# Permuting and scanning the sorted edges of 84 window groups between the message steps, with two casts of each message split on ScalarE

**Trace summary.** The page is one execution under the profiler, slowest core; times in us unless marked ns, Lnnn a source line. Parts: engine busy times, 40 slices in busy tenths (PEclk is TensorE's granted clock), DMA queues, the critical chain, the costliest instruction groups (busy, mean ns, idle before and its releaser), DMA issues. The chain is left out here.

```text
span 2090.2 us, 39392 instructions
## 1 busy us (share of the span) xinstructions
PE 1021.3 (49%) x13560; PEld 894.3 (43%) x13561; DVE 1451.7 (69%) x3307; ACT 677.8 (32%) x1766; POOL 1103.3 (53%) x1407
## 2 busy tenths in 40 slices
PE   0022545545455453222332324348667667886685
PEld 0011444444344442222332223347566666776575
DVE  2154666666566664445764557779999999989997
ACT  0012555555455552211221112312332332222322
POOL 7556554554555565566756667144444444444440
PEclk9965565766666655565555555668999999779987
DMA  9900233332233232233343324167877877778773
GB/s 272 147 11 11 70 80 80 81 79 77 68 85 80 77 85 65 66 95 102 102 108 84 95 56 111 64 167 194 208 200 202 207 202 202 193 185 202 209 189 78
DMA packets 433692, 255.34 MB, mean 122 GB/s; under 512 B 373693, under 2 KB 381117, under 8 KB 432813
## 3 DMA queue, kind: packets, MB, share of 16 engines
q1 hardware_dynamic: 283198, 144.42, 28.2%
q0 software_dynamic: 46976, 72.79, 13.4%
q10 hardware_dynamic: 103312, 35.54, 6.7%
HBM read 164.15 MB, written 88.42 MB: 121 GB/s over the span
## 5 line engine op out<-in xcount | busy, mean ns | idle before, releaser
L857 POOL DMA_INDIRECT by_win<-rows,idx_win x391 | 385.3, 986 | 342.4 <-DVE idx_win L366 222.0
L851 POOL DMA_INDIRECT xg_all<-in_x_dram,idx_src x391 | 392.2, 1003 | 184.0 <-issue 116.1
L1190 PE MATMUL ps<-ident,h 128*128 128x128 f32 x588 | 148.0, 402 | 495.3 <-ACT hT L1294 259.0
L1190 PEld LDWEIGHTS ps<-ident,h 128*128 128x128 f32 x588 | 101.7, 209 | 517.9 <-issue 340.2
L1408 POOL DMA_DIRECT2D rows<-by_win x98 | 50.8, 519 | 397.8 <-DVE arena L1439 334.6
L1268 ACT ACTIVATE sq<-xc 128x512 f32<-128x512 f32 x147 | 92.4, 629 | 394.3 <-DVE xc L960 293.8
L1413 POOL DMA_DIRECT2D rows<-flag_d x392 | 195.8, 507 | 12.0 <-issue 12.0
L1286 ACT ACTIVATE h<-xc,stat 128x64 f32<-128x64 f32 x784 | 196.3, 333 | 0.0
L1617 ACT ACTIVATE arena<-arena 96x512 bf16<-96x512 f32 x98 | 61.9, 631 | 393.4 <-DVE arena L1475 393.4
L1203 PE MATMUL ps<-wsT,hT 128*128 128x128 f32 x784 | 163.5, 377 | 37.5 <-DVE arena L1010 28.7
L1577 PE MATMUL ps<-arena 96*128 96x64 bf16 x2352 | 90.7, 198 | 181.2 <-DVE arena L1486 181.2
(11 more groups left out here) (199 smaller groups left out, 2486.3 us busy)
## 6 DMA issues: line engine op xcount, KB each, us to landing
rows<-message SPq DMA_DIRECT2D x784, 36.4 KB, 3.5
rows<-flag_d POOLq DMA_DIRECT2D x392, 72.0 KB, 3.8
rows<-s_d SPq DMA_DIRECT2D x98, 256.0 KB
out_dram<-rows ACTq DMA_DIRECT2D x97, 256.0 KB
message<-m_row SPq DMA_DIRECT2D x48, 388.0 KB
arena<-in_x_dram SPq DMA_DIRECT2D x70, 256.0 KB
s_d<-arena SPq DMA_DIRECT2D x70, 256.0 KB
zeros<-slot_d POOLq DMA_DIRECT2D x98, 144.0 KB, 3.7
```

Of the source, the lines that this page charges most:

```text
L851: nc.gpsimd.indirect_dma_start(out=xg[g % RX][:, t % GT, :], out_offset=None, in_=x, in_offset=bass.IndirectOffsetOnAxis(ap=idx_src[:, t:t ...
L857: nc.gpsimd.indirect_dma_start(out=by_win, out_offset=bass.IndirectOffsetOnAxis(ap=idx_win[0:parts, t:t + 1], axis=0), in_=rows[0:parts, t ...
L1190: last = nc.tensor.transpose(hT_of[kind][:, P * k:P * k + P], h[n % 2][:, 2 * k:2 * k + 2, :].rearrange("p a c -> p (a c)"), ident[:, :])
```

**Starting point.**

| | before |
|---|---|
| median of 3 runs | 2069.45 us (2058.22 to 2080.45) |
| profiled execution, its own time | 2092.19 us |
| span of the profile | 2090.2 us |
| DVE busy | 1451.7 us (69%) |
| PE busy | 1021.3 us (49%) |
| ACT busy | 677.8 us (32%) |
| POOL busy | 1103.3 us (53%) |

**Task.**

```python
# layer 0: message passing
h = relu(layernorm(x))
msg = h[src] * edge_weight[:, None]
x = x + segment_sum(msg, dst, N) @ W_neigh + b_neigh + h @ W_self.T

# layer 1: per node statistics of its edges (grouped by src), then an MLP
seg_sum = segment_sum(edge_attr, src, N)
seg_max = segment_max(edge_attr, src, N)      # 0 where a node has no edge
seg_mean = seg_sum / max(count, 1)
h = concat([seg_sum, seg_max, seg_mean, u], axis=1)
x = x + relu(h @ W1 + b1) @ W2 + b2
```

**Modification.** For the first 84 of the 98 window groups (6 of the 7 sorted batches) the permutation, both scans and the product for the mean run beside the message steps, some groups a step, once a batch is sorted. SyncE loads their rows, slots and flags, and stores the three scanned results to a new DRAM table `u_d`; the window stage loads them from there, in place of rows, slots and flags. Of the four operations that split a message, the two casts go from DVE to ACT, and the last one runs one step later. The key matmul of the sort has one PSUM buffer in place of two. The last 14 groups go as before.

```diff
+        u_d = dram("u_d", [WG, P, 3 * 2 * SL])
# SyncE
+                def early_load(g):
+                    b = g % E_RING
+                    if g >= E_RING:
+                        sp.wait_ge(w["pp"], g - E_RING + 1)
+                        sp.wait_ge(w["u"], g - E_RING + 1)
+                    sp.dma_start(e_rows[b][0:SL, :, :], win_rows[:, g * GT:g * GT + GT, :]).then_inc(early_in[b], 16)
+                    sp.dma_start(e_slot[b][0:SL, :], slot_d[g * GT:g * GT + GT, :].rearrange("w s -> (w s)").unsqueeze(0)
+                                 .to_broadcast([SL, GT * SL])).then_inc(early_in[b], 16)
+                    for q in range(4):
+                        two = flag_d[g * HALF + q].rearrange("f h s -> (f h s)")
+                        sp.dma_start(e_flag[b][DE * q:DE * q + DE, :, :].rearrange("p f s -> p (f s)"),
+                                     two.unsqueeze(0).to_broadcast([DE, u_w])).then_inc(early_in[b], 16)
+                def early_store(g):
+                    sp.wait_ge(w["u"], g + 1)
+                    sp.dma_start(u_d[g], e_u[g % RING][:, :, :].rearrange("p f s -> p (f s)")).then_inc(u_out[g % RING], 16)
...
                 for n in range(first_tail, len(steps) + LAG):
+                    if n not in batch_first:
+                        for v in early_of.get(n + 1, ()):
+                            early_load(v)
+                    for v in early_of.get(n - 1, ()):
+                        early_store(v)
+                    if n < len(steps) and steps[n][0] == "edge" and steps[n][1] in SORT_END:
+                        k = SORT_END.index(steps[n][1])
+                        sorted_rows(k)
+                        if k < BATCHES_EARLY:
+                            sp.wait_ge(order_out[k % 2], 64 * (k // 2 + 1))
+                    if n in batch_first:
+                        for v in early_of[n + 1]:
+                            early_load(v)
                     if n >= LAG:
                         store(n - LAG)
# DVE, message stage
-                    high[n] = own.note(nc.vector.tensor_copy(part[:, :, 0, :], value))
...
-                def keep_middle(n):
-                    middle[n] = own.note(nc.vector.tensor_copy(part[:, :, 1, :], rest[:, :, :]))
...
+                def early_perm(g):
+                    nc.vector.tensor_scalar(e_perm[g % 2], e_slot[g % E_RING][0:SL, :], row_n[0:SL, 0:1], None,
+                                            ALU.is_equal).then_inc(w["perm"], 1)
+                def early_scans(k):
...
+                            run = own.note(nc.vector.tensor_tensor_scan(e_u[b][:, 0, :], e_flag[f][:, 0, :], ps[pp_bank_early[b % 2]][:, 0:2 * SL], 0.0,
+                                                                        ALU.mult, ALU.add))
+                            own.note(nc.vector.tensor_tensor_scan(e_u[b][:, 1, :], e_flag[f][:, 1, :], ps[pp_bank_early[b % 2]][:, 0:2 * SL], 0.0,
+                                                                  ALU.min, ALU.max))
+                            nc.vector.tensor_tensor(e_u[b][:, 2, :], e_u[b][:, 0, :], e_flag[f][:, 2, :],
+                                                    ALU.mult).then_inc(w["u"], 1)
...
+                    keep_low(n - LAG - 1)
+                    meanwhile(n, 0)
                     keep(n, LAG)
-                    next(sort, None)
+                    meanwhile(n, 1)
# PE, message stage
                     step(step_of[kind, g])
+                    for v in early_of[step_of[kind, g]]:
+                        early_permute(v)
# ACT, message stage
+                def message_high(n):
+                    nc.scalar.activation(parts_of(m_row[g % 2][:, :, 0:KEY])[:, :, 0, :],
+                                         m_of[g % 2][:, :].rearrange("p (k c) -> p k c", c=D), ACT.Copy).then_inc(w["high"], 1)
+                def message_mid(n):
+                    nc.scalar.activation(parts_of(m_row[g % 2][:, :, 0:KEY])[:, :, 1, :], rest[:, :, :], ACT.Copy).then_inc(w["mid"], 1)
                 def step(n):
+                    message_high(n - LAG)
                     square(n)
...
+                    message_mid(n - LAG)
                     root(n)
# window stage: POOL, DVE, PE
+                    if g < EARLY_U:
+                        pool.dma_start(f_in[b][:, :, :].rearrange("p f s -> p (f s)"), u_d[g]).then_inc(a_loaded[b], 16)
+                        return
...
-                    if g + 1 < WG:
+                    if EARLY_U <= g + 1 < WG:
                         permute(g + 1)
...
-                    if g + 1 < WG:
+                    if EARLY_U <= g + 1 < WG:
                         scans(g + 1)
...
+                    if g < EARLY_U:
+                        f = f_in[g % RING]
+                        pe.wait_ge(a_loaded[g % RING], fed(g))
+                        scanned = (f[:, 0, :], f[:, 1, :], f[:, 2, :])
```

More of the change, by code:

```diff
@@ L650, in graph_layers @@
         r_win, r_dst = ranking("rank_win", "read"), ranking("rank_dst", "done", "h_used", "t_used")
+        RING = 4
+        flat = rows[:, :, :].rearrange("p t c -> p (t c)")
+        w = {n: sem(f"win_{n}") for n in ("bias", "perm", "pp", "u", "z", "hid", "v_ps", "v0", "high",
+                                          "left", "mid", "v", "sel", "pick", "picked", "o_ps", "y")}
+        ch_loaded = [sem(f"win_ch_loaded{b}") for b in range(RING)]
+        a_loaded = [sem(f"win_a_loaded{b}") for b in range(RING)]
+        u_out = [sem(f"u_out{b}") for b in range(RING)]
+        early_in = ch_loaded + [loaded["src"], loaded["edges"]]
+        early_before = [0] * RING + [32, 32]
         hg = {s: sem(f"hist_{s}") for s in ("oh", "used", "rows", "base")}
@@ L669, in graph_layers @@
         SORT_END = [at + 5 for at in SORT_AT]
-        assert EARLY < MG and SORT_END[-1] + 2 < MG
+        assert EARLY < MG and SORT_END[-1] + 2 < MG and SORT_END[-2] + 5 < MG
         def edge_load(eng, tile, source, what):
@@ L675, in edge_load, with early_rows @@
                           source[FT * P:E].rearrange("(p o) -> p o", o=1)).then_inc(loaded[what], 16)
-        k_ps = [ps[6 + b][0:SB, 0:SL] for b in range(2)]
-        z_ps = ps[5][0:SL, 0:SB]
+        k_ps = ps[6][0:SB, 0:SL]
+        z_ps = ps[6][0:SL, P:P + SB]
+        pp_bank_early = (7, 5)
+        E_RING = len(early_in)
+        def early_rows(at, k, c):
+            return flat[:, at:at + k * c].rearrange("p (k c) -> p k c", k=k)
+        PER_BATCH = SB // GT
+        BATCHES_EARLY = NB - 1
+        EARLY_U = BATCHES_EARLY * PER_BATCH
+        ch_before = [16 * 6 * len(range(b, EARLY_U, E_RING)) for b in range(RING)]
+        u_w = 3 * 2 * SL
+        e_width = GT * RE + GT * SL // 2 + u_w
+        e_rows = [early_rows(b * e_width, GT, RE) for b in range(E_RING)]
+        e_slot = [flat[:, b * e_width + GT * RE:b * e_width + GT * RE + GT * SL // 2].bitcast(BF16) for b in range(E_RING)]
+        e_flag = [early_rows(b * e_width + GT * RE + GT * SL // 2, 3, 2 * SL) for b in range(E_RING)]
+        e_u = [early_rows(E_RING * e_width + b * u_w, 3, 2 * SL) for b in range(RING)]
+        e_perm = [flat[0:SL, E_RING * e_width + RING * u_w + b * GT * SL:E_RING * e_width + RING * u_w + (b + 1) * GT * SL]
+                  for b in range(2)]
+        assert E_RING * e_width + RING * u_w + 2 * GT * SL <= NT * RE
+        early_of = {n: [] for n in range(len(steps))}
+        for k in range(BATCHES_EARLY):
+            first, last = step_of["edge", SORT_END[k] + 1], step_of["edge", SORT_END[k] + 5]
+            for j in range(PER_BATCH):
+                early_of[first + j * (last + 1 - first) // PER_BATCH].append(k * PER_BATCH + j)
+        batch_first = [n - 1 for n in early_of if early_of[n] and early_of[n][0] % PER_BATCH == 0]
         hT_of = {"node": ps[2], "edge": ps[0]}
@@ L798, in _ @@
                     sp.wait_ge(order_out[b], 64 * len(range(b, NB, 2)))
+                for b in range(RING):
+                    sp.wait_ge(u_out[b], 16 * len(range(b, EARLY_U, RING)))
                 sp.sem_inc(made["messages"], 1)
@@ L1021, in keep_left @@
                         return
-                    part, value = parts_at(steps[n][1])
-                    dve.wait_ge(own.sem, high[n])
-                    left_over[n] = own.note(nc.vector.tensor_tensor(rest[:, :, :], value, part[:, :, 0, :], ALU.subtract))
-                def keep_middle(n):
[L1027 to L1030, removed]
-                    middle[n] = own.note(nc.vector.tensor_copy(part[:, :, 1, :], rest[:, :, :]))
+                    g = steps[n][1]
+                    part, value = parts_at(g)
+                    dve.wait_ge(w["high"], g + 1)
+                    if g >= 1:
+                        dve.wait_ge(ln["kept"], step_of["edge", g - 1] + 1)
+                    nc.vector.tensor_tensor(rest[:, :, :], value, part[:, :, 0, :], ALU.subtract).then_inc(w["left"], 1)
                 def keep_low(n):
@@ L1035, in keep_low @@
                         return
```

(117 more changed lines are left out.)

33 lines of the change are left out of this document (13 added, 20 removed).

**Effect.** The kernel now needs 6.7% more time.

| | before | after |
|---|---|---|
| median of 10 runs | 2080.36 us (2058.22 to 2118.18) | 2235.0 us (2198.46 to 2256.39) |
| span of the profile | 2090.2 us | 2219.4 us |
| message stage ends (SyncE's first load of the window stage) | 1378.65 us | 1473.94 us |
| window stage, from there to the end | 711.5 us | 745.5 us |

The change made the kernel slower: ratio 1.067, 95% interval 1.059 to 1.075. (The ratio leaves out executions that a disturbed state of the chip had slowed; the medians do not.) Of the 129 us between the two profiles, 95 lie in the message stage and 34 in the window stage. The forecast was 2098 us, range 2038 to 2165.

The account below looks back on a forecast made before the run. The prediction took the DVE-ACT-PE loop to bound the window stage, and DVE's program-order waits for PE to limit absorption in the message stage. 2069 - 28 + 57 = 2098 us, range 2038 to 2165.

Parts of the forecast that it names:

- the window stage was to give 28 us: Window stage: 84 groups gain about 0.33 us each, since the subtraction can start only that much sooner.
- the message stage was to lose 57 us: Message stage: DVE gets net about 114 us more work, half absorbed in idle time, so plus 57 us.
- scans that leave the window stage give it little: Window stage: 2.01 us a group of DVE work leaves, but the loop shortens only some 0.33 us.
- the clock was taken as given: Window stage: 84 x 0.33 = 28 us gain, with the second MLP product's 1.55 us and the loop through PE unchanged.
- half of DVE's added work was to be absorbed: Message stage: DVE idle 36%, about 180 us of 510; half of the net 114 us absorbed, 57 us left.
- the hand-overs: Message stage: new operations add hand-overs between DVE and PE, a reason against full absorption; no size of their own.
- The transfers: Message stage: new loads and stores join the queues whose transfers, such as the sort's keys, hold up PE; no size.
- The rival: Message stage: interleaved operations fall wholly into DVE's idle time, length kept, end at about 2041 us; chance of faster 0.2.

**Why the prediction was wrong.**

**The outcome and its main cause.** The kernel became 6.7% slower, 129 us between the two profiles and 155 us between the medians. The larger part, 95 us, is that the permutation and the scans of 84 groups, put between the message steps, lengthen these steps: with their loads and stores left out the stage was still 112 us longer than with only the two casts moved and no early work, and 70 of these went with the permutation matmuls and with DVE and TensorE waiting for each other. The smaller part, 34 us, is TensorE's clock: over the first 84 groups of the window stage its mean fell from 0.94 to 0.70, and what was to be a gain became a loss. Of the forecast's miss the clock is the larger half: the window stage was to give 28 us and lost 34, the message stage was to lose 57 us and lost 95. That the kernel would get slower was forecast, with a chance of 0.65, but the clock had no part in that forecast.

**Right: scans that leave the window stage give it little.** The forecast followed the loop through DVE, ScalarE and TensorE, and said that a group would take 0.33 us less, not the 2.01 us of DVE work that left. At full clock a group took 6.44 us where it had taken 6.81: 0.37 us less.

**Wrong: the clock was taken as given.** The forecast made 84 x 0.33 = 28 us of it, at a TensorE as fast as before. Before the change the stage ran at 2.4 GHz for 328 us on end; with the permutation gone and the scans off DVE, TensorE does less in a shorter group, and the trace shows the level alternating: 13.7 us at 2.4 GHz (20.5 in three of the sixteen full beats), 23.9 us at 1.2 GHz. Just before each fall it did nothing unusual, only full-clock groups with a longest pause of 2.26 us, ahead of the matmuls that add the edges. That pause alone does not tell the two kernels apart: the kernel before had one of 2.16 us at the same place (first line, the changed kernel's second) and kept its level.

```profile
1602.21 0.86 PE L1577 MATMUL ps<-arena 96*128 96x64 bf16 x24 [2.16 <-DVE arena L1486]
...
1734.22 0.86 PE L1724 MATMUL ps<-arena 96*128 96x64 bf16 x24 [2.26 <-DVE arena L1629]
```

At the low level the second MLP product takes 2.80 us in place of 1.55, the loop goes through it, and the group takes 8.24 us. The mean of 7.47 us against 6.92 is 84 x 0.55 = 46 us lost, of which the stage as a whole shows 34: the first group's subtraction came 11 us after the stage's start where it had come 20 us after it, and the last 14 groups ran a little faster (6.92 us apart in place of 7.13). That the clock makes this loss is shown, not argued: 16 matmuls of no use added to each of the 84 groups of the changed kernel's window stage brought the clock to 0.87 and the group to 6.85 us; 24 brought the clock to 1.00, the group to 6.47 us and the median from 2235.0 to 2146.5 us. With the clock held, 84 groups gain 84 x (6.92 - 6.47) = 38 us on the kernel before, near the 28 us that were forecast. The Trainium skill, "TensorE: Matmul & The Clock Gate", section "A second HAM failure mode: psum-queue depth-cycling", tells of a kernel whose matmul groups are parted by short pauses so often, as it cycles through PSUM banks, that the clock swings between its two levels. This trace agrees as to the swing, with its 13.7 and 23.9 us; that the pauses cause it is not shown here.

**Wrong in size: half of DVE's added work was to be absorbed.** The forecast took the net 114 us of DVE work (169 added, 55 given to ScalarE) and put 57 us of it on the end, since DVE is idle for a third of the stage (the row gives 35%, not the 36% stated; the 180 us of idle time follow from 35%). The message stage grew by 95 us. Taken apart, from the first copy of a message's destination numbers to the start of the window stage:

| step | begins | ends | length | difference |
|---|---|---|---|---|
| before | 852.4 us | 1378.7 us | 526.3 us | |
| casts on ScalarE, last step deeper | 858.6 us | 1358.0 us | 499.4 us | -27 us |
| and DVE's four operations for 84 groups, no waits for TensorE | 853.5 us | 1394.6 us | 541.1 us | +42 us |
| and the permutation matmuls, with the waits between the two engines | 840.4 us | 1451.5 us | 611.1 us | +70 us |
| and the loads and stores (the change) | 852.2 us | 1473.9 us | 621.7 us | +11 us |

Each line is one profile, so a term is good to some 10 us. DVE's own time was absorbed better than the forecast had it: 170 us of work cost 42 us, and together with the 27 us that the casts and the deeper last step gave, that is 15 us net, not 57. What failed is the step that charged the work by its busy time: the hand-overs were named, as a reason for not absorbing more, and given no price of their own. With the permutation matmuls that they belong to they cost more than the work. In the run with the loads and stores left out TensorE stood 116 us waiting for DVE's compare, which stands behind message work in DVE's program, and DVE stood 90 us ahead of the scan, whose matmul stands behind message work in TensorE's. Each engine takes its program in order, so each such wait also holds up the message step behind it. The matmuls' own time on TensorE is in the 70 us too, and no run parts it from the waits.

**The transfers.** The forecast feared the queues, without a price. In the changed kernel they show as 31 us that DVE waited for flags ahead of the compare, and the 11 us of the table (21 in two further profiles with the same message stage) are little more than the spread. But with the loads and stores kept and the arithmetic left out, the stage took 594.9 us, 96 us more than with the casts alone: SyncE fell 17.0 us behind with the stores of the messages. In the changed kernel the waits for the scans hold the loads back, and it is 0.7 us behind. So the arithmetic alone makes nearly the whole loss, and so do the transfers alone, and the two overlap. Without the hand-overs the change might gain no more than some 27 to 37 us in this stage (621.7 to 632.0, less 594.9, an estimate from these runs) before the transfers hold it. Whether another order or another queue for them would save it was not tried.

**The rival.** The strongest way to a faster kernel was that all the added work falls into idle time, for 2041 us. DVE's idle time did hold most of its own work (all but 42 of 170 us), but not the permutation and the waits, and the window stage would still have lost its clock: with no early work in the message stage at all, the casts on ScalarE and the same window stage, the kernel took 2111.3 us, 1.7% more than before.

**What to carry to other kernels.**

Work moved into another engine's idle time can cost more by its hand-overs than by its busy time (here 70 us, with the matmuls between them, against 42): count how often two in-order engines must wait for each other per moved piece, and price that by itself. Putting the pieces where both ends are already past should help, but was not tried here. Where two parts of a change each lengthen a stage when alone, look at what the second sets as a limit before removing the first. Before taking matmuls out of a loop, or shortening a loop around them, look at the granted clock in that stretch and price the loop at both levels (here 6.44 and 8.24 us); a gain on one engine can be lost to the clock of another. Where a stage gets longer after work was taken out of it, compare the mean of one and the same instruction before and after.

**What the runs showed of the hardware.**

- In a loop whose group takes 6.44 us at the full clock, TensorE's level swung with a regular beat: 13.7 us (at times 20.5) at 2.4 GHz, 23.9 us at 1.2 GHz, over nearly 600 us. With 16 more matmuls a group it dropped for 6.8 us in every 27; with 24 more it did not drop in 618 us.
- Matmuls that compute nothing made the kernel faster: 24 a group took 88 us off its median (2235.0 to 2146.5 us).
- Two casts of a split on ScalarE took 0.58 and 0.62 us in place of 0.68 and 0.44 us on DVE, so one of them got slower, and the message stage, with the split's last step also moved one step later, still ended 21 us sooner.
